# Two one-tensor comparisons of the edge loop rewritten as two-tensor comparisons with broadcast operands

### What is the reference?

```python
xn = _layernorm(x, axis=-1)
row, col = (ei[0], ei[1])                                # src, dst
filt = jax.nn.silu(rbf @ Wf1 + bf1) @ Wf2 + bf2
msg = x[col] * filt                                      # x is xn here
agg = jax.ops.segment_sum(msg, row, num_segments=x.shape[0])
h = jax.nn.silu(agg @ Wu1 + bu1) @ Wu2 + bu2
```

### What was edited?

The comparison that makes `spread` used a per-partition scalar, `half_f[:, 0:1]`; it now is a `tensor_tensor` of the same 128x256 elements whose second operand is that column broadcast along the row. The two comparisons that make `same` for a pair, 128x128 each with its own per-partition scalar, become one `tensor_tensor` of 128x2x128 elements, whose second operand is two columns of `src_f`, each broadcast over 128 elements. Values, buffers, waits and semaphore counts stay as they are.

```diff
@@ indicate
-                V.tensor_scalar(spread[:, j % 2, :], id_row[:, p, ds(2 * EC + j * PC, PC)], g.half_f[:, 0:1], None,
-                                ALU.is_equal).then_inc(spread_ready, 1)
+                V.tensor_tensor(spread[:, j % 2, :], id_row[:, p, ds(2 * EC + j * PC, PC)],
+                                g.half_f[:].to_broadcast([P, PC]), ALU.is_equal).then_inc(spread_ready, 1)
@@ equal
-                for t in (2 * j, 2 * j + 1):
-                    op = V.tensor_scalar(same[:, p, t, :], id_row[:, p, ds(t * PC, PC)].bitcast(I16),
-                                         g.src_f[:, ds(c * ET + t, 1)], None, ALU.is_equal)
-                op.then_inc(same_ready, 1)
+                V.tensor_tensor(same[:, p, 2 * j:2 * j + 2, :], id_row[:, p, ds(2 * j * PC, 2 * PC)].bitcast(I16).rearrange("p (t n) -> p t n", n=P),
+                                g.src_f[:, ds(c * ET + 2 * j, 2)].unsqueeze(2).to_broadcast([P, 2, P]),
+                                ALU.is_equal).then_inc(same_ready, 1)
```

### What does the profiler show before the change?

One profiled execution on the slowest core, in us unless ns is written; L12 is line 12 of the kernel. 1 busy time (PEld: TensorE's weight loads), 2 busy tenths in 40 slices (PEclk: granted clock), 3 DMA queues, 4 the chain that ended last, 5 costly groups with the idle time before them and its releaser, 6 DMA issues. The chain is left out here.

```text
span 2077.8 us, 39078 instructions
## 1 busy us (share of the span) xinstructions
PE 1860.0 (90%) x9844; PEld 1532.7 (74%) x9844; DVE 1534.2 (74%) x3845; ACT 1331.1 (64%) x2412; POOL 1435.3 (69%) x997
## 2 busy tenths in 40 slices
PE   4989999999899989998899889998998288699998
PEld 3667888788778877887788778886787266477778
DVE  6966877777678767876787778776776187888856
ACT  4547766776577657765776677667675056677743
POOL 2216888888888888888888888888888574355600
PEclk9999999999999999999999999999999589899999
DMA  9787888988888888888988888888888794000012
GB/s 369 312 307 175 161 153 167 180 153 153 160 169 159 158 159 161 162 160 156 167 162 156 156 168 163 148 168 160 160 149 128 169 346 144 12 1 0 0 31 104
DMA packets 288989, 325.50 MB, mean 157 GB/s; under 512 B 30118, under 2 KB 251721, under 8 KB 288688
## 3 DMA queue, kind: packets, MB, share of 16 engines
q0 software_dynamic: 112896, 102.81, 40.4%
q1 hardware_dynamic: 172576, 217.21, 32.7%
q10 hardware_dynamic: 3280, 2.83, 0.5%
HBM read 167.64 MB, written 154.97 MB: 155 GB/s over the span
## 5 line engine op out<-in xcount | busy, mean ns | idle before, releaser
L994 POOL DMA_INDIRECT sums<-x_rows,out_idx x784 | 1219.2, 1555 | 284.3 <-issue 205.9
L1048 PE MATMUL bank<-wf,x_rows 128*128 128x256 f32 x3136 | 795.4, 382 | 0.0
L1048 PEld LDWEIGHTS bank<-wf,x_rows 128*128 128x128 f32 x3136 | 542.4, 191 | 53.2
L1172 ACT ACTIVATE x_rows<-bank,bf 128x512 f32<-128x512 f32 x392 | 269.9, 689 | 288.2 <-PE bank L1026 285.9
L1300 DVE TENSOR_TENSOR bank<-bank,x_rows 128x512 f32<-128x512 f32 x392 | 271.7, 693 | 126.0 <-PE bank L1048 118.6
L1268 DVE TENSOR_TENSOR msg_low<-bank,msg_high 128x512 fp32r<-128x512 f32 x392 | 271.2, 692 | 126.4 <-ACT msg_high L1192 124.3
L1046 PE MATMUL bank<-gnn_bf_halves,ones 128*128 128x256 f32 x784 | 295.5, 377 | 0.0
L1192 ACT ACTIVATE msg_high<-bank 128x512 fp32r<-128x512 f32 x392 | 234.2, 597 | 89.2 <-DVE bank L1300 87.3
L1199 ACT ACTIVATE x_rows<-bank 128x512 f32<-128x512 f32 x392 | 235.8, 602 | 43.4 <-PE bank L1036 35.7
L1180 ACT ACTIVATE x_rows<-pair 128x516 f32<-128x516 f32 x392 | 234.1, 597 | 38.7 <-DMA sums<-x_rows,out_idx 37.9
L1026 PE MATMUL bank<-attr_parts,wf_parts 128*128 128x512 f32 x392 | 225.0, 574 | 23.4 <-DVE attr_parts L1253 20.2
(11 more groups left out here) (331 smaller groups left out, 2710.5 us busy)
## 6 DMA issues: line engine op xcount, KB each, us to landing
window<-xn_halves SPq DMA_DIRECT2D x392, 128.0 KB, 2.9
sums<-gate SPq DMA_DIRECT2D x32, 800.0 KB, 10.4
x_rows<-id_rows SPq DMA_DIRECT2D x98, 256.0 KB, 5.0
x_rows<-attr_rows SPq DMA_DIRECT2D x98, 256.0 KB, 4.7
xn_halves<-xn_halves SPq DMA_DIRECT2D x7, 1792.0 KB, 6.6
x_rows<-id_rows SPq DMA_DIRECT2D x98, 128.0 KB
sums<-x_rows,out_idx POOLq DMA_INDIRECT x784
res<-sums SPq DMA_DIRECT2D x24, 512.0 KB, 7.0
```

What stands on the lines that cost most here:

```text
L994: nc.gpsimd.indirect_dma_start(g.sums_dram[k], bass.IndirectOffsetOnAxis(ap=out_idx[:, ET * c + t:ET * c + t + 1], axis=0), summed[c % 2][ ...
L1048: mm = T.matmul(out, hidT[:, j // 2, f, ds((2 * (j % 2) + t) * P, P)], g.wf2[:, f, :], start=False, stop=f == CB - 1)
L1172: A.activation(hidT[:, h, f, :], hps[:], ACT.Silu, bias=g.bf1[:, f:f + 1]).then_inc(hid_ready, 1)
```

### How fast was the old version?

| | before |
|---|---|
| median of 3 executions | 2079.9 us |
| profiled execution, its own time | 2079.94 us |
| its span | 2077.8 us |
| PE busy | 1860.0 us (90%) |
| DVE busy | 1534.2 us (74%) |
| POOL busy | 1435.3 us (69%) |
| ACT busy | 1331.1 us (64%) |
| scatters (POOL, L994) | 784, 1219.2 us busy |
| spread (DVE, L1263) | 392, 160.0 us busy |
| same (DVE, L1279) | 784, 200.1 us busy |

### What was expected?

The prediction took GpSimd's scatters to bound the edge loop, with TensorE nearly full too. It counted +1 us for spread and -3 us for the scatters, giving 2078 us, with a range of 2066 to 2087 us.

### Did it help?

The edit cost 0.53% of the run time.

The changed kernel took 2092.6 us (median of 8 runs, 2082.3 to 2099.4) where the kernel before took 2079.9 us: a ratio of 1.0053, with a 95% interval of 1.0031 to 1.0077. It is slower, by 11 us (6 to 16 us). One execution of the kernel before took 4682 us; it counts as a slow run, and the ratio is taken without it. The 27 executions of the changed kernel on record took 2082.0 to 2100.9 us, median 2091.3 us. Both kernels vary by 15 us and more from run to run (the kernel before by 2073 to 2093 us in a later comparison); the profiled execution of the changed kernel took 2100.9 us and is one of the long ones, so its span of 2099.1 us must not be set against 2077.8 us as it stands.

What follows compares the result with a forecast made beforehand.

Steps and rivals of the forecast that it cites:

- GpSimd sets the pace of the edge loop: Edge loop: 784 scatters at 1.84 us each, 1443 us of a loop of 1471 us.
- the spread comparison would grow by 0.02 to 0.07 us: VectorE in the edge loop: the two-tensor form over 256 elements takes 0.423 us, +0.02 to +0.07 us a step.
- the pair for same shrink to 0.42 us: VectorE in the edge loop: two 128-element comparisons, together 0.47 us, become one of about 0.42 us, -0.05 us or better.
- the sum within 20 us of zero: VectorE over 392 steps: its total change is within 0.05 us a step of zero, almost none reaching the scatters.
- scatters and comparisons might hold each other: Edge loop, GpSimd and VectorE: if they hold each other, up to 12 us come back; counted as -3 us.
- its strongest rival: Edge loop: VectorE operations with both tensors in SBUF delay 784 scatters by 0.03 us each, 2103 us; slower had chance 0.20.
- the later spread at 1 us: TensorE's 148 waits for spread: 0.07 us more at each would be 10 us, mostly swallowed; counted as +1 us.

### Why was the prediction wrong?

**It said that GpSimd sets the pace of the edge loop. Right.** Each scatter takes 1.54 us and 0.30 us of issue, 784 of them, in a loop of 1469 us; all but 28 us of the loop are that floor. With 0.69 us more of VectorE work in each of 392 steps the kernel took 78 us more, so what waits on VectorE stands close behind.

**It said that the spread comparison would grow by 0.02 to 0.07 us and the pair for same shrink to 0.42 us. Right in both sizes.** They took 0.424 us and 0.415 us, and VectorE's busy time fell from 1534.2 to 1501.5 us, 33 us where the prediction had put the sum within 20 us of zero. It also said that nothing of this would make the kernel faster, and nothing did.

**It said that scatters and comparisons might hold each other and that up to 12 us would come back, and counted 3 us of it as a gain. This step failed, with the wrong sign.** They do hold each other, but in two kinds of meeting, and the change ended only the harmless one. Where a comparison begins 0.4 to 1.0 us into a scatter, the old one-input form was stretched (spread to 0.495 us on average and up to 0.697 us, for a median of 0.353 us) and the scatter was not; the new form is not stretched, which frees VectorE alone, an engine with time to spare. Where a scatter begins under a comparison, both forms hold it, and the new form holds it longer: `same` for up to 0.25 us instead of 0.06 us, `spread` for up to 0.26 us instead of 0.13 us. Instead of 3 us less, the scatters took 7.1 us more (1219.2 to 1226.3 us), and those over 1.62 us rose from 37 to 73.

**It named the true cause as its strongest rival, a VectorE operation with both tensors in SBUF that delays the scatters, and argued it away with a misread row.** The evidence against it was that the scatter under way when an attr_parts subtraction (1002.11 us) began took 1.54 us. That scatter had begun at 1000.82 us, 1.3 us earlier, and only a scatter that begins under the operation is held. The next one began at 1002.67 us, with 0.13 us of the subtraction left, and got away with 1.55 us:

```profile
1002.67 1.55 POOL L994 DMA_INDIRECT sums<-x_rows,out_idx  x1 [0.30 <-issue]
...
1002.11 0.69 DVE L1253 TENSOR_TENSOR attr_parts<-x_rows,attr_parts 40x512 fp32r<-40x512 f32 x1
```

The counterexample was in the prediction's own rows: a longest scatter of 2.05 us. It is the one at 1178.40 us, 0.05 us after an attr_parts subtraction had begun, and 24 of the 37 long scatters of the kernel before are of this kind. The rival's condition was too narrow, as one-input comparisons from SBUF hold scatters too. Its size, 0.03 us on each scatter or 2103 us, was too high; it was 0.009 us on each (7.1 us over 784).

**The main cause, outright.** A scatter that begins while VectorE runs an operation with all its inputs in SBUF is held until that ends, less 0.13 us, and the change made these operations longer: two comparisons of 0.278 us for `same` became one of 0.415 us, and `spread` went from 0.353 to 0.424 us. The holding under `same` rose from 0.3 and 0.6 us in two profiles of the kernel before to 6.8 and 6.7 us in two of the changed one, that under `spread` from 2.5 to 3.4 and 3.6 us. That made the 784 scatters 5 to 7 us longer together (1219.2 and 1220.7 us in two profiles of the kernel before, 1226.3 and 1225.9 us in two of the changed one), in the loop whose pace they set. With the change to same alone, which leaves spread as it was and takes work off VectorE, the scatters took 1225.9 us and the kernel lost 7.5 us (ratio 1.0036, 1.0012 to 1.0059). The holding was isolated by an extra operation of 0.69 us in each step: with one input in PSUM none of the long scatters began under it, with both in SBUF 121 did, and the scatters took 1252.2 us instead of 1213.1 us. That pair of kernels had equal times (2164.1 and 2160.4 us), as VectorE was by then too full for GpSimd to set the pace; that a held scatter costs its length where GpSimd does set it rests on the run with same alone and on the lengths of the loop, and is argued. Whether a second tensor input adds anything to the length is open: no kernel was run with the pair for `same` as one longer one-input operation. The one-input forms held scatters by the same rule if these began 0.09 us or more after them, the two-tensor forms from 0.04 us on.

The Trainium skill, on the page "SBUF — State Buffer" under "Who interferes with whom", says that a VectorE instruction with two SBUF inputs contends with a GpSimd instruction that reads SBUF, through a port pair that both share; the trace agrees, if the scatter's reading of its 128 row numbers at its start counts as such a read (argued; it fits that only the first 0.12 us matter). The traces show more than this: the one-input comparisons of the kernel before, with nothing in PSUM, held 50 scatters for 2.8 us in all. Under "SBUF: two separate sides" the Trainium skill calls the pair an exclusive lock, held for the whole instruction; the held scatters agree, being late by the remainder of the operation less 0.13 us, up to 0.52 us.

**It put the later spread at 1 us. Likely too small, by one or two profiles each.** TensorE's waits for spread came to 75.3 and 66.6 us in two profiles of the kernel before and to 80.3 and 78.6 us in two of the changed one. Without scatters and issue, the loop held 16.6 and 17.8 us of gaps before and 20.3 and 21.8 us after. With spread alone changed it was 22.0 us, with spread made late by two one-input comparisons 23.0 us, with same alone changed 17.7 us. So some 4 us of the loop's growth of about 10 us go with the later spread. The times don't resolve it (ratio 1.0011, 0.9989 to 1.0034, with the two one-input comparisons), and in one kernel with the late spread but a shorter attr_parts the gaps were 17.5 us; about half of the gaps' time ends, by the profiles, with the landing of an earlier scatter. This part stays likely, not shown.

**What the two profiles differ in beyond this is clock.** The profiled spans are 21 us apart, the measured medians 9 to 13 us. The loop grew by 10.8 us, the stretch between loop and last stage by 2.7 us, and the last stage by 8.4 us, at a granted clock of 0.86 against 0.97 for the same 704 matmuls. Two other kernels, the one with spread in two one-input parts and the one with same alone changed, kept the short last stage. The single executions don't put the loss down to the clock: the granted clock of a whole execution was 0.965 or more in 20 of 55 executions of the kernel before and in 11 of 37 of the changed one, with medians of 2079.0 and 2083.3 us, and below 0.965 in the others, with medians of 2087.8 and 2095.2 us. The changed kernel is slower at either. The loop's 8 to 12 us cover the measured 11 us (6 to 16), and the 9 us (3 to 16) of a later comparison, without the last stage.

### What carries over to other kernels?

Where GpSimd's indirect DMAs set the pace, count what VectorE runs at the moment they begin: a saving on an engine with time to spare can cost on the one without. Fewer and longer instructions with all inputs in SBUF are worse neighbours for such DMAs than more and shorter ones, or ones with an input in PSUM. This can be estimated beforehand, from the rule and durations above, if 784 scatters begin evenly over 1,470 us. An operation can hold those that begin between 0.09 us (one input; 0.04 us with two) after its start and 0.13 us before its end, for half that stretch on average: 0.7 us for the 784 old comparisons for `same` and 6.3 us for the 392 new ones, where 0.3 to 0.6 us and 6.7 to 6.8 us were measured. For the new `spread` the same estimate gives 7 us, and 3.4 to 3.6 us were measured, as scatters and steps are not independent. And a maximum far above the median (2.05 us against 1.54 us) has a cause that the timelines of two engines side by side show in a minute; the row that is to refute a theory must be one in which the theory says that something happens.

### What did the runs show of the hardware?

- An indirect DMA issued by GpSimd that begins 0.04 us or more after a VectorE operation with both inputs in SBUF, and while it runs, lasts 1.54 us plus that operation's remainder less 0.13 us, at most 2.06 us. Of the scatters that began under the extra operation of 0.69 us, at least 0.04 us after its start and 0.20 us before its end, 121 of 127 were over 1.62 us; with one of its inputs in PSUM, none of 78.
- One-input comparisons from SBUF do both. 256 elements from uint8 (0.353 us) held 42 scatters in the kernel before, for 2.5 us in all and 0.13 us at most; the 128-element ones from int16 (0.278 us), 784 of them, held 8, for 0.05 us at most. A scatter that began less than some 0.09 us after them was not held. And where they themselves began 0.4 to 1.0 us into a scatter, they were stretched, up to 0.697 us and 0.605 us, and the scatter was not. The two-tensor comparisons were not stretched there (0.43 us at most).
- Taking away the operation that held most did not lower the sum: 7.3 us under attr_parts became 1.3 us, and the holding under the other two rose from 8.9 to 13.8 us. So meetings of VectorE's and GpSimd's instructions can't be counted as independent; that they fall into step with each other in the loop would explain it, but is not shown.
- The same last stage takes 95.2 or 103.6 us, by the granted clock (0.97 or 0.86 on average). Which it is went with when the stage began in all ten profiles.
